# Tile 0's second layer split by output columns, and another order of the last steps, in a fused attention and sparse network kernel

**Profiler page.** One profiled execution on the slowest core, in us unless ns is written; L12 is line 12 of the kernel. 1 busy time (PEld: TensorE's weight loads), 2 busy tenths in 40 slices (PEclk: granted clock), 3 DMA queues, 4 the chain that ended last, 5 costly groups with the idle time before them and its releaser, 6 DMA issues.

```text
span 971.7 us, 18997 instructions
## 1 busy us (share of the span) xinstructions
PE 925.1 (95%) x6771; PEld 490.0 (50%) x6771; DVE 844.6 (87%) x2291; ACT 588.0 (61%) x782; POOL 762.0 (78%) x655
## 2 busy tenths in 40 slices
PE   4758899999999999999999999999999999999987
PEld 2424455555555555555555555555555545555544
DVE  5889889998888988888898888888988888898887
ACT  6798646665555666655566665555666655566551
POOL 1647878888888888898888888888888898888853
PEclk9978999999999999999999999999999999999999
DMA  9786736546644564565446556554565565546541
GB/s 331 262 196 116 134 61 115 113 94 120 109 96 91 97 120 96 112 115 103 83 93 120 104 103 120 108 88 99 99 116 99 112 120 88 105 81 120 98 85 46
DMA packets 322370, 111.06 MB, mean 114 GB/s; under 512 B 308448, under 2 KB 308704, under 8 KB 321504
## 3 DMA queue, kind: packets, MB, share of 16 engines
q1 hardware_dynamic: 318432, 102.42, 53.8%
q10 hardware_dynamic: 3840, 7.41, 2.1%
HBM read 24.34 MB, written 8.39 MB: 34 GB/s over the span
## 4 chain that ended last, share of the span: by engine, by line
PE 84%; DVE 7%; issue 3%; DMA 3%; POOL 2%; ACT 0%; SPq 0%; DVEq 0%; ACTq 0%; POOLq 0%
PE proj L964 44%; PE p_ffn L1074 11%; PE p_ffn L1082 10%; PE p_wo L1096 8%; PE p_av L1036 3%; PE sbank L1027 3%; PE p_av L1047 3%; DMA area<-in_L_ffn_W_syn_dram 1%; PE sbank L972 1%; DMA area<-in_L_attn_Wk_dram 1%; PE sbank L1140 1%; DVE cand L1466 1%; DVE area L1518 1%; DMA area<-in_L_attn_Wo_dram 1%; DVE area L1566 0%
## 5 line engine op out<-in xcount | busy, mean ns | idle before, releaser
L964 PE MATMUL proj<-wqkv,xT 128*128 128x512 f16 x1152 | 261.5, 385 | 0.5 <-ACT area L448 0.5
L964 PE MATMUL proj<-wsynT,xT 128*128 128x512 f16 x1024 | 239.9, 383 | 0.0
L964 PEld LDWEIGHTS proj<-wqkv,xT 128*128 128x128 f16 x1152 | 112.4, 99 | 128.4 <-issue 5.7
L964 PEld LDWEIGHTS proj<-wsynT,xT 128*128 128x128 f16 x1024 | 95.2, 98 | 101.5 <-issue 2.5
L758 POOL TENSOR_TENSOR hl<-area,hl 128x2048 f16<-128x2048 f32 x31 | 128.5, 4145 | 4.3 <-ACT hl L559 4.3
L1074 PE MATMUL p_ffn<-woutT,area 128*128 128x512 f16 x496 | 115.1, 384 | 1.6 <-issue 1.6
L470 ACT ACTIVATE area<-area 128x1024 f16<-128x1024 f32 x64 | 64.1, 1049 | 82.2 <-POOL area L717 82.2
L1082 PE MATMUL p_ffn<-woutT,area 128*128 128x512 f16 x496 | 112.3, 379 | 0.8 <-DMA area<-hl 0.8
L1466 DVE MAX8 cand<-area 128x8 f32<-128x128 f32 x512 | 107.7, 278 | 1.1
L1354 DVE SCALAR_TENSOR_TENSOR area<-proj,c,gb 128x512 f32<-128x512 f32 x128 | 92.7, 744 | 6.8 <-PE proj L964 4.5
L763 POOL TENSOR_TENSOR ahl<-pair_a,ahl 128x512 f16<-128x512 f32 x32 | 37.1, 1159 | 72.4 <-DVE area L1566 72.4
(11 more groups left out here) (249 smaller groups left out, 1812.9 us busy)
## 6 DMA issues: line engine op xcount, KB each, us to landing
xrn<-in_L_attn_x_dram SPq DMA_DIRECT2D x32, 256.0 KB, 3.3
out_dram<-pair_b SPq DMA_DIRECT2D x29, 256.0 KB, 2.0
woutT<-in_L_ffn_W_syn_dram ACTq DMA_DIRECT2D x2, 1024.0 KB, 11.3
area<-in_L_ffn_W_syn_dram ACTq DMA_DIRECT2D x2, 1024.0 KB, 11.9
woutT<-in_L_ffn_W_out_dram SPq DMA_DIRECT2D x2, 1024.0 KB, 6.6
area<-in_L_attn_Wq_dram ACTq DMA_DIRECT2D x1, 1024.0 KB, 6.9
area<-in_L_attn_Wk_dram ACTq DMA_DIRECT2D x1, 1024.0 KB, 9.8
area<-in_L_attn_Wv_dram ACTq DMA_DIRECT2D x1, 1024.0 KB, 12.0
```

Of the source, the lines that this page charges most:

```text
L964: last = nc.tensor.matmul(bank, xT[:, b.par, k, :], w, start=m == 0, stop=m == len(pairs) - 1)
```

**Starting point.**

- time, median of 3 runs (lowest to highest): 971.98 us (971.32 to 972.30)
- the profiled execution's own time, and its span: 973.6 us, 971.7 us
- PE, DVE, ACT, POOL busy, share of the span: 95%, 87%, 61%, 78%
- chain that ended last: PE 84%, DVE 7%, issue 3%, DMA 3%, POOL 2%
- L1074, high half of the second layer: 496 matmuls, 115.1 us
- L1082, low half of the second layer: 496 matmuls, 112.3 us
- L1518, VectorE's selection of hidden values: 31 operations, 2758 ns each

**Reference program.**

```python
x = L0_attn_x                                  # (4, 1024, 512)
xn = layernorm(x)
# attention: 16 heads of 32, chunks of 128 rows, state kv carried from chunk to chunk
q, k, v = rotary(xn @ Wq), rotary(xn @ Wk), xn @ Wv
inter  = (q * q_decay) @ kv
intra  = ((q @ k.T) * dmask) @ v
kv     = r_C * kv + (k * k_decay).T @ v
attn   = rms_norm(inter + intra, rms_w) @ Wo
# network: 2048 hidden values a row, the top 204 of them kept
z      = xn @ ternary_quant(W_syn).T + b_syn
thresh = top_k(z, 204)[-1]
hidden = where(z >= thresh, relu(z), 0)
net    = layernorm(xn + hidden @ ternary_quant(W_out).T + b_out, gamma, beta)
out    = x + attn + net
```

**Change tried.** Tile 0's second layer becomes `first_network`: 32 steps over 384 of the output columns (in parts of 128 and 256), then 32 over the quarter that lands last; tile 1's sum of squares and its flag are inside it, and tile 1's flag is no longer ahead of it. GpSimd's bias adds for tile 1 wait for tile 0's hidden values. In the last steps `scores(T31, 3)` stands ahead of `attention_projected(T30)`, `last_failures` ahead of `network_low(T30)`, ScalarE's `last_high(0)` and `(1)` ahead of `out_normalised(T29)`, GpSimd's `attention_low(T31)` ahead of `out_root(T29)` with a wait for the first quarter of hidden values, and VectorE's `segments(T31, 0)` between its probabilities.

```diff
 # ScalarE, last_steps
                 attention_high(T31)
-                out_normalised(T29)
                 last_high(0)
                 last_high(1)
+                out_normalised(T29)
                 last_high(2)
 # GpSimd, step
                 if t.n == 1:
+                    wait(pool, "h_ready", u, 1, 1)
                     biases(t)
 # GpSimd, last_steps
                 root_of_squares(T31)
+                pool.wait_ge(S["hq_ready"], 1)
+                attention_low(T31)
                 out_root(T29)
-                attention_low(T31)
                 out_scaled(T29)
 # TensorE, network_high
-                if d.n == 0:
-                    for q in range(4):
-                        pe.wait_ge(S[f"outT{q}"], 16)
 # TensorE
+            def first_network(u):
+                d = Tile(0, 0)
+                wait(pe, "hiT", d, 16, 16)
+                for q in (0, 2, 3):
+                    pe.wait_ge(S[f"outT{q}"], 16)
+                for k in range(2 * NB):
+                    if k == 6:
+                        squares_summed(u)
+                    if k == 7:
+                        failures(u)
+                    if k == NB:
+                        wait(pe, "loT", d, 16, 16)
+                    for cols in (slice(0, P), slice(2 * P, E)):
+                        nc.tensor.matmul(p_ffn[:, cols], hT[:, k, :], woutT[:, k % NB, cols],
+                                         start=k == 0 and cols.start == 0, stop=False, skip_group_check=True)
+                pe.wait_ge(S["outT1"], 16)
+                for k in range(2 * NB):
+                    last = nc.tensor.matmul(p_ffn[:, P:2 * P], hT[:, k, :], woutT[:, k % NB, P:2 * P],
+                                            start=False, stop=k == 2 * NB - 1, skip_group_check=True)
+                last.then_inc(S["ffn_done"], 1)
 # TensorE, network_low
-                    if k == 5 and between:
+                    if k == 4 and between:
 # TensorE, step
-                if u and u.n < 2:
+                if u and u.n == 0:
                     failures(u)
-                if d:
-                    network_high(d, None if d.n == 0 else lambda: failures(u))
+                if d and d.n == 0:
+                    first_network(u)
+                elif d:
+                    network_high(d, lambda: failures(u))
                     network_low(d)
...
                 projection(b, 6)
-                squares_summed(t)
+                if t.n != 1:
+                    squares_summed(t)
 # TensorE, last_steps
             def last_sums():
-                last_failures()
                 wait(pe, "att_added", T31, 1, 0)
                 factors_spread(T31)
...
                 earlier_values(T31)
+                scores(T31, 3)
                 attention_projected(T30)
-                scores(T31, 3)
                 values(T31, 0)
...
                 network_high(T30, lambda: squares_summed(T31), 11)
+                last_failures()
                 network_low(T30, last_sums)
 # VectorE, last_steps
                 probs(T31, 1)
+                segments(T31, 0)
                 probs(T31, 2)
                 probs(T31, 3)
-                segments(T31, 0)
                 segments(T31, 1)
```

**Forecast.** The prediction took TensorE, 95% busy, to bound the steady loop, so its idle or low-clock time counts in full. 972.0 less 4.0 at the start and 1.1 at the end gave 966.9 us, 965.2 to 969.6 in 8 cases of 10.

**Outcome.** Change in run time: -0.48%.

The changed kernel takes 967.99 us (median of 5 runs, 966.99 to 968.75), the kernel before 971.98 (5 runs, 971.32 to 973.44). The ratio is 0.9952, 95% interval 0.9941 to 0.9964: 3.5 to 5.7 us faster, 4.7 at its middle. The profiled execution took 968.75 us and its span is 966.8.

What follows compares the result with a forecast made beforehand.

Steps and rivals of the forecast that it cites:

- Both waits vanish, 2.3 us: Start of tile 2's step: TensorE's waits for tile 1's flag (0.72 us) and the last weight quarter (1.58) disappear, saving 2.3 us.
- The clock stays at its upper level, 1.5 us: Start of tile 2's step: without idle time before them, the high half's 16 matmuls avoid the low clock, saving 1.5 us.
- 64 more weight loads, 0.3 us: Tile 0's second layer: the column split adds 64 weight loads with narrow matmuls over the same columns, costing 0.3 us.
- Holding the adds back gives perhaps 0.5 us: Tile 0's selection on VectorE: 3.43 us beside GpSimd's bias adds, against a 2.76 mean; delaying the adds saves perhaps 0.5.
- Sum at the start: 4.0: Start of tile 2's step and tile 0's selection before it: all start terms together save 4.0 us.
- End: 1.1 us: Last steps: reordering GpSimd and ScalarE starts the last network near 957.0 instead of 958.05; the end saves 1.1 us.
- the scores moved ahead fill an idle stretch: Last steps: earlier scores use TensorE's idle time; VectorE's selection ends some 0.6 us earlier, about paying for the moved flag.

**Why the forecast was right in the sum, and where its parts were off.**

The forecast was 966.9 us, as 972.0 less 4.0 at the start and 1.1 at the end; 967.99 was measured. The main cause of the measured gain is the start of tile 2's step: the stretch from tile 0's selection of hidden values to tile 2's q transposes went from 34.48 to 29.30 us, 5.2 us, because TensorE no longer idles 2.3 us there, runs tile 0's second layer at its upper clock, and is reached sooner by a shorter selection. With the edits at the start alone and the last steps as before, the kernel took 967.75 us, the whole change 967.99, and the kernel before 972.28 and 971.98 beside them.

- **"Both waits vanish, 2.3 us."** These are TensorE's waits for tile 1's flag and for the last quarter of the weights. Right, and 0.45 small: with the split of tile 0's second layer alone it started 2.75 us earlier, counted from the start of tile 0's selection, since tile 1's sum and flag no longer stand ahead of it either.
- **"The clock stays at its upper level, 1.5 us."** Right, and 0.2 small. The high half of tile 0's second layer took 5.30 us before, in a window with a clock of 0.72, and 3.62 us with the idle time filled by matmuls whose results nothing reads, though it started at nearly the same moment: 1.7 us. That kernel was 1.1 to 2.8 us faster than before for this alone. The Trainium skill, page "TensorE: Matmul & The Clock Gate", section "What's actually happening", says that the array's clock is gated by how busy the engine has just been, and that the number of matmuls that one and the same kernel runs at the low clock at its start varies from run to run. The traces agree with the first by the filled idle time, and show the like of the second in mid-kernel: with the bias adds held back alone TensorE was idle 2.02 us at the same place and the clock did not fall.
- **"64 more weight loads, 0.3 us."** Right. The second layer in two parts took 7.24 us, with the sum and the flag inside it, in one piece at the upper clock 6.90.
- **"Holding the adds back gives perhaps 0.5 us."** GpSimd adds biases for tile 1 while VectorE selects the hidden values of tile 0. This term was too small. The selection went from 3.43 to 2.35 us, and all behind it came earlier: held back alone, the adds brought the second layer forward by 1.35 us, and on top of the split they gave 1.1. The forecast compared with the 2.76 us that the operation takes on average, beside other work of GpSimd; undisturbed it takes 2.35. The Trainium skill, page "SBUF — State Buffer", section "SBUF: two separate sides", says that a VectorE instruction with two inputs in SBUF and a GpSimd instruction that reads SBUF lock each other out of a port pair for a whole instruction, whichever starts first. The traces agree: the selection reads z twice. Before, the first add started with it and took the same 1.27 us as by itself, while the selection took 1.08 more; the second add, begun beside the selection, took 3.32 us, and 1.28 where it runs behind it.
- **"Sum at the start: 4.0."** 5.2 in the profiled executions: 2.75 and 1.7, less 0.3, and 1.1 for the adds. What the edits give one at a time doesn't add up to it: the split alone gave 4.1 and the adds alone 3.0, since with either of them the clock stayed up, and its 1.7 us is counted in both.
- **"End: 1.1 us."** This step failed. From tile 31's q transposes to the end were 37.82 us before and 37.70 after. What failed in it is that "the scores moved ahead fill an idle stretch" and let VectorE finish its search 0.6 us earlier. The fourth group of scores needs the bank of the first, so it waits for VectorE's first probabilities. TensorE's idle stretch does begin earlier than they are ready, but the first eight matmuls of the projection of tile 30's attention used to stand in it. With the scores in front TensorE waited 3.67 us, and the projection came 6.99 us after the q transposes instead of 3.38, and took 4.04 us for 12 matmuls, with a clock of 0.66 from 935 to 940 us, where 2.75 is usual. VectorE then waited 1.01 us for the projection, so its search ended no earlier: the flag came 18.80 us after tile 30's selection, and 18.79 before. The low half of tile 30's network now stands behind this flag and started 17.1 us after the q transposes, against 15.7. What the other reorderings won was spent on this: ScalarE's copies ahead of the normalisation let the last network start 0.44 us after the second transpose instead of 1.12, and it started 24.08 us after the q transposes against 24.17. The forecast had 23.1 (957.0 less 933.88).
- With the scores put back behind the projection VectorE had no such wait, and the flag came 17.53 us after tile 30's selection; with the last steps as before and no fall of the clock (the edits at the start alone) it was 18.30. So an earlier search was there to be had, and not from the scores: what is left of the change for VectorE is a part of its search moved in between its probabilities. But TensorE then idled 1.84 us ahead of the flag and ran the low half at a low clock, 5.2 us for 3.5. With that idle time filled too, the stretch was 36.5 us, 1.35 under before. So the forecast size of the end was there in one execution, by another order and with the idle time filled. The times can't confirm it: 966.33 us with the scores back, 966.92 with the idle time filled too, 967.75 with the last steps as before.

The sum came out near the forecast because a start 1.2 us better met an end 1.0 us worse; that the two errors cancelled is luck. The stages add up to 5.3 us less, and the profiled spans differ by 4.9, as the 29 steps between were 0.5 us longer in that execution. The medians differ by 4.0 and the ratio of the times is 4.7 us, with an interval of 3.5 to 5.7, so that all of these fit. How often the kernel before has the low clock at the start of tile 2's step is not known from one profile; if some executions don't have it, the times must gain less than the stage does.

Five executions in which the last steps are those of the kernel before took 37.82, 38.01, 37.41, 38.58 and 37.81 us for them. The clock fell at different places in them: in the values of tile 31 and the high half of tile 30's network in the first and the last, in the low half in the fourth (4.22 us for 11 matmuls against 2.54), and not at all in the second and third. It doesn't explain all of the scatter, as these two differ by 0.6 us. The 0.1 us that the whole change won there is within it.

**What to carry to other kernels.**

- An idle stretch of TensorE can cost more than its length: here one of 2.30 us was followed by 1.7 us lost in the matmuls behind it. Price both, but the clock once: two edits that each keep it up share that part.
- Before an instruction is moved ahead of another on an in-order engine, read what it waits for, not only where the engine is idle. Work that already stands inside the idle stretch is held up behind it, and so is an engine that waits for that work.
- Where two engines work side by side on SBUF, compare the slowed operation with its shortest occurrence, not with the mean.

**What the runs showed of the hardware.**

Ten matmuls whose results nothing reads, in an idle stretch of TensorE, made a kernel 1.1 to 2.8 us faster, out of 972. The clock was 1.00 in the stretch behind them, where it had been 0.72.

The clock fell in one execution and not in another after idle stretches of like length. At the start of tile 2's step, 2.30 us of idle time were followed by a high half of 5.30 us, and 2.02 us, with the adds held back, by one of 3.61. The last steps are one and the same code in the kernel with only the second layer split and in the one with only the idle time at the start filled. In both TensorE waited 2.05 us there for GpSimd's half of tile 30's attention; the next 16 matmuls for tile 31's values took 1.08 us in the first and 0.65 in the second.

Matmuls of 128 columns cost little more for each column than those of 512: 32 of them over the last quarter ran in 1.79 us (from 113.90 to 115.69), 56 ns each, while a step of 512 in the low half took 216 (3.45 us for 16, from 112.54 to 115.99 with the adds held back alone).
